# Attention scores and row maxima as 32-row products on three row strips, in a fused patch, attention and expert kernel

**Trace summary.** How to read it: one execution, slowest core, us unless ns; L and a number is a source line. 1 busy time by engine, 2 the same in 40 slices (tenths; PEclk the granted TensorE clock), 3 DMA queues, 4 the chain that set the end, 5 groups by cost and what they waited for, 6 DMA issues and landing times.

```text
span 1632.3 us, 45807 instructions
## 1 busy us (share of the span) xinstructions
PE 1456.6 (89%) x14287; PEld 1287.7 (79%) x14288; DVE 1110.6 (68%) x3571; ACT 614.2 (38%) x1274; POOL 614.3 (38%) x1130
## 2 busy tenths in 40 slices
PE   5699999999999999999999999840069999999997
PEld 4588888887888888888788888730059999999996
DVE  5556666666666666666666666558858888888886
ACT  1244334434433533443443353214024444434442
POOL 5122332422333232233233324126525555555554
PEclk9799999999999999999999999965569999999999
DMA  6122332222222132222223222137001111111111
GB/s 160 41 67 50 70 75 53 63 68 67 56 72 71 50 69 67 62 60 68 71 53 71 74 50 65 45 98 209 0 11 46 42 41 45 44 41 38 44 42 29
DMA packets 116677, 99.98 MB, mean 61 GB/s; under 512 B 58313, under 2 KB 103444, under 8 KB 116651
## 3 DMA queue, kind: packets, MB, share of 16 engines
q1 hardware_dynamic: 107820, 83.23, 21.0%
q0 software_dynamic: 8832, 16.45, 3.3%
HBM read 52.96 MB, written 18.44 MB: 44 GB/s over the span
## 4 chain that ended last, share of the span: by engine, by line
PE 62%; DMA 10%; issue 8%; DVE 6%; SPq 6%; ACT 6%; ACTq 0%; DVEq 0%; POOL 0%; POOLq 0%
PE ST L1140 12%; DMA img<-in_x 10%; PE G L911 8%; PE Y L1163 6%; PE ST L939 4%; PE G L876 4%; PE G L923 4%; PE Y L979 4%; PE G L1151 4%; PE Y L1169 4%; PE ST L943 3%; PE ST L965 3%; SPq L482 2%; PE G L852 2%; ACT imgH L677 2%
## 5 line engine op out<-in xcount | busy, mean ns | idle before, releaser
L965 PE MATMUL ST<-arena,KT 97*117 97x324 f32 x768 | 271.4, 439 | 0.0
L685 ACT ACTIVATE PR<-ST 117x648 f32<-117x648 f32 x192 | 136.0, 709 | 233.9 <-PE ST L965 233.9
L562 POOL TENSOR_TENSOR gpause<-neghalf 128x1 f32<-128x1 f32 x120 | 23.1, 193 | 399.6 <-DVE TK L1425 305.2
L1333 DVE TENSOR_REDUCE M<-ST 108x4 f32<-108x468 f32 x288 | 162.0, 637 | 2.0 <-PE ST L943 0.6
L979 PEld LDWEIGHTS Y<-V,PR 117*54 117x54 f32 x4608 | 123.0, 130 | 42.7 <-ACT PR L685 22.2
L965 PEld LDWEIGHTS ST<-arena,KT 97*117 97x117 f32 x768 | 127.2, 183 | 36.6 <-issue 1.3
L876 PE MATMUL G<-WEH,imgH 121*108 121x194 f32 x512 | 139.4, 272 | 0.3 <-DVE WP L1277 0.3
L979 PE MATMUL Y<-V,PR 117*54 117x17 f32 x4608 | 132.4, 203 | 6.5 <-ACT PR L685 5.6
L876 PE MATMUL G<-WEH,imgL 121*108 121x194 f32 x512 | 133.1, 260 | 0.0
L876 PE MATMUL G<-WEL,imgH 121*108 121x194 f32 x512 | 133.0, 260 | 0.0
L833 ACT CAST HTH<-G 128x384 fp32r<-128x384 f32 x176 | 75.7, 481 | 132.8 <-PE G L1151 132.8
(11 more groups left out here) (249 smaller groups left out, 3629.8 us busy)
## 6 DMA issues: line engine op xcount, KB each, us to landing
img<-in_x SPq DMA_DIRECT2D x32, 741.1 KB
scratch<-dispatched SPq DMA_DIRECT2D x92, 102.0 KB, 1.9
V<-VT SPq DMA_DIRECT2D x32, 258.2 KB
arena<-QS SPq DMA_DIRECT2D x192, 40.5 KB, 2.0
W<-in_w SPq DMA_DIRECT2D x4, 1152.0 KB
W<-in_w SPq DMA_DIRECT2D x8, 576.0 KB, 10.1
V<-VT SPq DMA_DIRECT2D x32, 129.1 KB
QDb<-QSb SPq DMA_DIRECT2D x192, 20.2 KB
```

The lines of the kernel that those rows point to most:

```text
L685: nc.scalar.activation(PR[:, n % 4, :, :], ST[0:KW, 2 * (n % 2):2 * (n % 2) + 2, 0:HG * QB], ACT.Exp).then_inc(a_exp, 1)
L965: last = mm(ST[0:KW, bank, 0:HG * QB], KT[:, g, QB * t:QB * t + KW], QD[:, g:HEADS:2, QB * t:QB * t + QB], start=False, stop=True)
L1333: v.tensor_reduce(M[:, 4 * n:4 * n + 4], ST[0:2 * QB, n % 4, 0:4 * KW].rearrange("p (h k) -> p h k", h=4), AX_X, ALU.max, negate=True).the ...
```

**Timings so far.**

| | before |
|---|---|
| median of 3 runs | 1631.11 us (1624.95 to 1635.02) |
| profiled execution's own time | 1634.14 us |
| its span | 1632.3 us |
| TensorE matmul busy | 1456.6 us (89%) |
| TensorE weight load busy | 1287.7 us (79%) |
| VectorE / ScalarE / GpSimd busy | 1110.6 / 614.2 / 614.3 us |
| mean granted TensorE clock | 0.946 |
| TensorE matmul busy in 500 to 900 us | 394.88 of 400 us |

**Task.**

```python
tn = (t - mu) * rsqrt(var + EPS) * ln_gamma + ln_beta        # t: patches with four shifted copies
h = concat([einsum('bnp,pd->bnd', tn, W) + b, txt], axis=1)  # (32, 324, 192)
# attention on layernorm(h)
q, k, v = split(x @ W_attn + b_attn, 3)
att = einsum('bhqd,bhkd->bhqk', q, k) / sqrt(16)
att = where((j <= i) & (j > i - 64), att, -inf)
y = einsum('bhqk,bhkd->bhqd', softmax(att), v)
h = h + y @ W_proj + b_proj
# experts on layernorm(h): best of 8, capacity 1.25 N / 8, gelu MLP 192 -> 768 -> 192
h = h + where(keep, expert(x), x) * prob_max
```

**Modification.** Queries and keys are taken in strips of 32 rows (two heads). Each product reads 32 rows of one strip, and three products in a row use three different strips (rows 0, 32 and 64) and write three different banks. `QD` and `QDb` shrink from 12 and 6 row groups with zeros to two forms, one for each head of a strip; ScalarE writes them from PSUM with a per-row scale that is 0.25 or 0, and the 12 DMAs go. The maxima and the negated row maxima are handled per pair of blocks (`u`); the maxima enter the scores through the mask product: a 118th row of `MM` (bf16) with a row of ones in `identx`. The exponential handles three banks at once. The patch product of batch i + 1 moves in between the maxima of batch i and uses one bank; `ST` has three banks, `G` four. Batch i's scores follow in the same turn, and its third weighted sum in the next. The row sum of the squares is three additions in place of a reduction.

```diff
-            def scores(a, n):
-                ...
-                for g in range(2):
-                    bank = 2 * (n % 2) + g
-                    mm(ST[0:KW, bank, 0:HG * QB], identb[0:KW, 0:KW],
-                       mtb[0:KW, min(t, 2), :].unsqueeze(1).broadcast_to([KW, HG, QB]), start=True, stop=False)
-                    last = mm(ST[0:KW, bank, 0:HG * QB], KT[:, g, QB * t:QB * t + KW],
-                              QD[:, g:HEADS:2, QB * t:QB * t + QB],
-                             start=False, stop=True)
+            def scores(a, j):
+                if j == 0:
+                    pe.wait_ge(a_qk, 4 * a + 4)
                     pe.wait_ge(d_max, UNITS * a + UNITS)
+                else:
+                    pe.wait_ge(a_exp, 3 * a + j)
+                pe.wait_ge(s_mrow[j], 16 * (a + 1))
+                for r in range(RG):
+                    mm(ST[0:KW, r, 0:8 * QB], identx[:, :],
+                       MM[:, 2 * j:2 * j + 2, 4 * r:4 * r + 4, :].rearrange("p t h q -> p t (h q)"),
+                       start=True, stop=True, skip_group_check=True)
+                for s in range(2):
+                    t = 2 * j + s
+                    for g in range(2):
+                        for r in range(RG):
+                            place = 2 * QB * (2 * s + g)
+                            last = mm(ST[0:KW, r, place:place + 2 * QB], KT[32 * r:32 * r + 32, g, QB * t:QB * t + KW],
+                                      QD[32 * r:32 * r + 32, :, g, QB * t:QB * t + QB],
+                                      start=False, stop=True, skip_group_check=True)
                 last.then_inc(p_st, 1)
...
-            def maxima(i, back):
-                pe.wait_ge(s_qdb, 16 * HG * (i + 1))
-                ...
-                    for m in range(4):
-                        p, t = (4 * n + m) // NBLK, (4 * n + m) % NBLK
-                        last = mm(ST[0:2 * QB, n % 4, KW * m:KW * m + KW],
-                                  QDb[:, p, t, :, :].rearrange("p w q -> p (w q)"),
-                                  KTb[:, p % 2, QB * t:QB * t + KW], start=False, stop=True, skip_group_check=True)
+            def maxima(i, u, back):
+                if u == 0:
+                    pe.wait_ge(a_qb, i + 1)
+                    ...
+                for r in range(RG):
+                    if u > 0:
+                        pe.wait_ge(d_max, UNITS * i + RG * (u - 1) + r + 1)
+                    mm(ST[0:2 * QB, r, 0:4 * KW], identb[0:2 * QB, 0:2 * QB],
+                       mqb[:, 2 * min(u, 1):2 * min(u, 1) + 2, :].unsqueeze(2).broadcast_to([2 * QB, 2, 2, KW]),
+                       start=True, stop=True, skip_group_check=True)
+                for m in range(4):
+                    t, g = 2 * u + m // 2, m % 2
+                    for r in range(RG):
+                        last = mm(ST[0:2 * QB, r, KW * m:KW * m + KW],
+                                  QDb[32 * r:32 * r + 32, g, t, :, :].rearrange("p s q -> p (s q)"),
+                                  KTb[32 * r:32 * r + 32, g, QB * t:QB * t + KW],
+                                  start=False, stop=True, skip_group_check=True)
...
             def queries_keys(i):
                 ...
                 for g in range(2):
                     act.wait_ge(p_qkv, 6 * i + g + 3)
+                    for w in range(2):
+                        nc.scalar.activation(QDb[:, g, :, w, :], G[0:HC, 2 + g, 0:T].rearrange("p (t q) -> p t q", q=QB),
+                                       ACT.Identity, scale=cst[0:HC, C_QM + w:C_QM + w + 1])
+                for g in range(2):
+                    act.wait_ge(p_qkv, 6 * i + g + 5)
+                    last = copy(KTb[:, g, PAD:PAD + T], G[0:HC, g, 0:T])
+                last.then_inc(a_qb, 1)
+                ...
+                for g in (1, 0):
+                    copy(KT[0:HC, g, PAD:PAD + T], G[0:HC, g, 0:T]).then_inc(a_qk, 1)
+                for g in range(2):
+                    for w in range(2):
+                        last = nc.scalar.activation(QD[:, w, g, :], G[0:HC, 2 + g, 0:T], ACT.Identity,
+                                              scale=cst[0:HC, C_QM + w:C_QM + w + 1])
+                    last.then_inc(a_qk, 1)
...
-            def body(i, front, back, route):
+            def body(i, front, back, route, more):
                 b, c = i - 1, i - 2
                 if front:
+                    x_turn(i, back)
                 if back:
+                    weighted(b, 2)
                 if front:
+                    for m in range(3):
+                        project_v(i, m, back)
                 if back:
+                    y_turn(b, 1)
+                    y_turn(b, 2)
                 if front:
+                    project_qk(i, 0)
+                if route:
+                    prefixes(c, not back)
+                if front:
+                    for n in range(1, 4):
+                        project_qk(i, n)
+                    maxima(i, 0, back)
+                if more:
+                    tokens(i + 1, 0, range(0, 6))
+                if front:
+                    max_turn(i, 0, route)
+                    maxima(i, 1, back)
+                if more:
+                    tokens(i + 1, 0, range(6, PCH))
+                    tokens(i + 1, 1, range(0, 3))
+                if front:
+                    max_turn(i, 1, route)
+                    maxima(i, 2, back)
                 if back:
+                    for j in range(3):
+                        project_out(b, j, front)
                 if front:
+                    scores(i, 0)
+                    max_turn(i, 2, route)
+                if more:
+                    tokens(i + 1, 1, range(3, PCH))
+                    patch_squares(i + 1)
+                if front:
+                    scores(i, 1)
+                    weighted(i, 0)
+                    scores(i, 2)
+                    weighted(i, 1)
+                    y_turn(i, 0)
```

More of the change, by code:

```diff
@@ L49 @@
 ORDER = [0, 3, 1, 4, 2, 5]
-UNITS = HG * NBLK // 4
+RG = HG // 2
+PAIRS = NBLK // 2
+GROUPS = 2 * RG
+UNITS = PAIRS * RG
 PATCH_DIM = 16 * 16 * 15
@@ L70 @@
 C_CNT = C_EI + EXPERTS
-C_KI = C_CNT + 1
+C_QM = C_CNT + 1
+C_KI = C_QM + 2
 M_UT = 0
@@ L221, in build @@
         setup_turn.close()
-        PR = batch("PR", [KW, 4, 2, HG * QB])
+        PR = batch("PR", [KW, 2, RG, 2, 2, 2, QB])
         batch("WS_rest", [128, 5 * PCH * D - 4 * HEADS * QB])
@@ L225, in build @@
         identb = batch("identb", [128, 128], BF16)
+        identx = batch("identx", [KW + 1, KW], BF16)
         utrib = batch("utrib", [128, 128], BF16)
-        mqb = batch("mqb", [2 * QB, NBLK + 2, KW], BF16)
-        mtb = batch("mtb", [128, 3, QB], BF16)
+        mqb = batch("mqb", [2 * QB, 4, KW], BF16)
+        MM = batch("MM", [KW + 1, NBLK, 2 * HG, QB], BF16)
         GM = batch("GM", [PIX, 5, PCH])
@@ L307, in build @@
         s_txt = sem("s_txt")
-        s_qd = sem("s_qd")
-        s_qdb = sem("s_qdb")
         s_v = sem("s_v")
-        s_mrow = sem("s_mrow")
+        s_mrow = [sem(f"s_mrow{u}") for u in range(PAIRS)]
         s_pd = sem("s_pd")
@@ L366, in build @@
         d_oh = sem("d_oh")
-        d_mt = sem("d_mt")
+        d_mt = [sem(f"d_mt{u}") for u in range(PAIRS)]
         d_pref = sem("d_pref")
@@ L451, in _, with next_img, body @@
             load_txt(0)
[L452 to L470, removed]
+            def next_img(i):
+                sp.wait_ge(a_sq, i)
+                sp.wait_ge(a_ih, i)
+                sp.wait_ge(g_il, i)
+                load_img(i)
+            def body(i, more, more2):
+                if more2:
+                    next_img(i + 2)
                 if not (isinstance(i, int) and i == 0):
@@ L478, in front, with max_row @@
                     sp.dma_start(win[0:before, par, 1:3, :], VT[VTOK - before:VTOK, 0:2, 0:VD]).then_inc(s_v, 16)
[L480 to L483, removed]
+                def max_row(u):
+                    sp.wait_ge(d_mt[u], i + 1)
+                    sp.dma_start(MM[KW:KW + 1, 2 * u:2 * u + 2, :, :].rearrange("o t h q -> o (t h q)").rearrange(
+                        "o (m q) -> o m q", q=2 * QB), mT[:, u, :]).then_inc(s_mrow[u], 16)
+                max_row(0)
+                max_row(1)
                 if more:
@@ L487, in front @@
                     load_txt(i + 1)
[L489 to L494, removed]
+                max_row(2)
+            next_img(1)
+            body(0, True, True)
+            with sp.Fori(1, NB - 2) as i:
+                body(i, True, True)
+            body(NB - 2, True, False)
+            body(NB - 1, False, False)
             sp.wait_ge(d_row, NB)
@@ L553, in _ @@
             gp.wait_ge(g_we, 3)
-            nc.gpsimd.memset(QD[:, :, :], 0.0).then_inc(g_set, 1)
-            gp.wait_ge(g_set, 7)
-            nc.gpsimd.memset(KT[HC:HC + 1, :, :], 1.0).then_inc(g_set, 1)
             nc.gpsimd.memset(YT[HC:HC + 1, :, :], 1.0).then_inc(g_set, 1)
-            gp.wait_ge(g_set, 9)
```

(216 more changed lines are left out.)

308 lines of the change are left out of this document (135 added, 173 removed).

**After the run.** New time over old: 1.1182, so slower.

The kernel became slower: 1822.86 us, median of 4 runs (1820.48 to 1823.42), against 1628.03 us for the kernel before beside it; the ratio is 1.1182, 95% interval 1.1146 to 1.1219. The forecast was 1548 us.

What follows compares the result with a forecast made beforehand. TensorE was taken to bound the loop over 32 batches; 3.5 us less work minus 1.0 us of waits per batch gave 80 us less, 1551 us. The forecast was 1548 us, range 1475 to 1610.

Steps and rivals of the forecast that it cites:

- TensorE bounds the loop, and its work shrinks by about 3.5 us per batch: Loop over 32 batches: TensorE is the limit, busy 395 of 400 us; its score and maxima products save 3.5 us per batch.
- a case of 2.3: Score products bound by weight loads: 36 f32 products at 0.117 us take 4.2 us; 2.3 us saved, the maxima gaining nothing.
- one of 5.5 us: Score and maxima products at best: three strips side by side, two thirds go, 4.3 + 1.2 = 5.5 us saved per batch.
- Waits of the new order: 1 us per batch: TensorE in the loop: shorter cover for the normalised rows, key copy and row maxima add 1 us of waits per batch.
- 6 us of cover on TensorE: Two shorter score steps and two weighted sums cover about 6 us of the 6.2 us from patch sums to normalised rows.
- A wait costs its length: TensorE in the loop: waits entered the sum as 1.0 us per batch, with no clock term.
- The strongest way to a slower kernel: Strips run one behind another, loads exposed, and waits hold TensorE 2 us per batch: 1695 us; slower given 0.11.
- The sum of 2.5 us per batch and 1548 us: Whole loop: 32 x (3.5 - 1.0) = 80 us less, so 1551 us; the forecast was given as 1548 us.

**Why the prediction was wrong.**

The main cause of the slowdown is a collision of two engines that the new order of GpSimd made, and the fall of TensorE's clock behind it. GpSimd's 3.59 us image subtraction now starts 0.14 us after VectorE's normalised rows (XN), whose three instructions take 4.14 us in place of 0.96; TensorE idles 3.4 us for them in every batch, and its granted clock then stands at 0.50 (1.2 GHz), in one batch for 13 us (7 to 27 us in others). Its mean from 300 to 900 us is 0.82, against 1.00 before the change. When the subtraction merely waited for XN, the changed kernel took 1556.24 us, 4.7% less than the kernel before (1634.97 us beside it) instead of 11.8% more. Of the 8.5 us per batch that this gave, 5.4 us were the clock's and 3.1 us the wait's, as a run showed in which TensorE worked on needless products through the wait (1651.58 us, XN as late as ever, clock 1.00).

Step by step:

- *TensorE bounds the loop, and its work shrinks by about 3.5 us per batch.* Right in the sum. The f32 score products fell from 6.5 to 3.0 us per batch and those of the maxima from 1.9 to 1.0 us, 4.4 us together; TensorE's busy time per batch fell by 3.4 us, from 591.92 / 600 x 31.4 = 31.0 us to 573.14 / 600 x 28.9 = 27.6 us with the subtraction held back, and where the other 1.0 us went was not traced. That 3.5 us was met is in part luck: it was picked between a case of 2.3 and one of 5.5 us. The case of 2.3 us priced the products one behind another at the rate of weight loads, 0.117 us each. They take 1.0 / 12 = 0.084 us with three strips in turn, and 2.0 / 12 = 0.17 us with one strip's products in a row, at which 36 of them would take 6.0 us and save next to nothing.
- *Waits of the new order: 1 us per batch.* This is the step that failed: TensorE's waits came to (54.4 + 11.5 + 3.3) / 16 = 4.3 us per batch, 3.4 us of them for XN. The chain from the patch sums to XN was read from the old trace as 6.2 us, and set against 6 us of cover on TensorE, with XN at its old 0.96 us. The chain's instructions were the same, but their neighbour was not: the prediction did not look at what GpSimd does at that moment in the new order. With the subtraction held back the chain takes 6.3 us (575.07 to 581.39 us) and TensorE waits 0.26 us for XN, so the reading of cover was right for an undisturbed chain. With the waits for the copy of the keys (0.7 us) and for the row maxima (0.2 us) that makes 1.2 us per batch, close to what was forecast.
- *A wait costs its length.* The sum had no term for the clock, though the clock made 5.4 of the 8.5 us. The trace of before held one case of it: some 2 us behind 0.76 us of idle time, its longest wait between 300 and 900 us, the clock stood at 0.54 for 3.5 us, the only such stretch there:

```profile
626.60 1.38 PE L979 MATMUL Y<-V,PR 117*54 117x17 f32 x48 [0.76 <-ACT PR L685]
```

```profile
628.50:632.00 3.50, 3.50 (x20) 2.48 (x19) 2.57 (x12) 1.41 (x5) 0.00 (x0) 0.54 0.00 0
```

- *The strongest way to a slower kernel: strips one behind another, 2 us of waits, 1695 us.* The direction happened, not for that reason. With strips alternating the f32 products overlap and run at full clock. The kernel before, which has no strips, took 1830.74 us with the same kind of collision put into it, about what the whole change took. With one strip's products in a row and the subtraction held back the changed kernel took 1779.71 us, so this path, had it come, was priced too low.
- *The sum of 2.5 us per batch and 1548 us.* With the collision taken out the batch fell from 31.4 to 28.9 us and the kernel took 1556 us, so the terms that were counted were sized about right; what was missed was one more, the collision with 3.1 us of waiting and 5.4 us of slow clock. The 3 us between the sum's 1551 us and the forecast of 1548 us have no term.

A page bears on the collision. The Trainium skill, "SBUF — State Buffer", section "Who interferes with whom", says that VectorE's `tensor_scalar`, where it runs in a mode that uses both ports, contends with GpSimd for a shared port pair, and that the later of the two is blocked for the whole of the other's instruction. The trace agrees: in the batch read, one of the three XN instructions took 3553 ns, close to the subtraction's 3.59 us, and the other two about 0.37 us.

**What to carry to other kernels.**

When a change reorders an engine that is off the critical path, look at what each of its long instructions will now run beside; a VectorE step that is short in the old trace may not stay so beside a long GpSimd instruction, as XN's 0.96 us became 4.14 us here. Price an idle stretch of TensorE by what follows it too: here 3.1 us of waiting cost 5.4 us more through the clock. Where a large regression appears, try whether one added wait removes it before the new products are given up.

**What the runs showed of the hardware.**

- Only some vector instructions were held by GpSimd. Beside the subtraction that was made to wait for XN (581.52 to 585.06 us in that run), the reciprocal and the product that read PSUM took 0.23 and 0.36 us as ever, but a product of two SBUF operands that usually takes 0.17 us took 0.59 us and ended within 0.04 us of the subtraction:

```profile
584.24 0.36 DVE L1384 TENSOR_TENSOR ysb<-Y,rec 118x192 f32<-118x192 f32 x1
584.51 0.59 DVE L1425 TENSOR_TENSOR LG<-ROW 128x24 f32<-128x24 f32 x1
```

  The Trainium skill, "SBUF — State Buffer", section "Who interferes with whom", says that vector instructions with two SBUF inputs contend with a GpSimd instruction that reads SBUF; this row agrees.
- The clock can fall without an idle stretch before it. With the products of one strip in a row and the subtraction held back (1779.71 us) it fell to 0.51 for 14 us after 18.5 us in which TensorE was busy for 18.26 us, and did so 11 times between 300 and 900 us. Busy means here that instructions were in flight. The Trainium skill, "TensorE: Matmul & The Clock Gate", section "What's actually happening", gives an idle stretch as what brings the low level; that fits the kernel after, while this run shows no such stretch. Nor does each short wait bring it: with the subtraction held back, 0.7 us of waiting in every batch went with a clock of 1.00. What in the run with one strip brought it down stays open.
- Three strips in turn, each with a bank of its own, gave a factor of 2.0 on f32 products of 108 columns (1.0 against 2.0 us for 12), and 0.34 against 0.37 us on 12 bf16 ones of 117. The Trainium skill, "TensorE: Matmul & The Clock Gate", section "Measured speedup vs the span model", has 3.07 for four strips at 512 columns; these short products got less from their three. Why the bf16 products hardly depend on the order was not tried.
